# Attention of the second layer: maxima and key-major products interleaved bank by bank, the weighing split, the division moved by one head

## The chip, the core and the metric

The kernel runs on one core of one Trainium2 chip. Times are device microseconds (us) from start to end of one execution. A tensor engine (PE) multiplies matrices into eight banks of accumulation memory (PSUM); a vector engine (DVE), a scalar engine (ACT) and GpSimd (POOL) do the rest, and SyncE (SP) issues transfers. Each engine has its own instruction stream, in the order of the program, and they meet at semaphores.

## What is computed

Two transformer layers over 4 batches of 256 queries and 512 keys, width 128. The part that matters here is the attention of the second layer, with 16 heads of width 8:

```
scores = jnp.einsum('bhsd,bhtd->bhst', qh, kh) / math.sqrt(D_K)
scores = jnp.where(mask == 0, jnp.float32(-1000000000.0), scores)
attn = jax.nn.softmax(scores, axis=-1)
out = jnp.einsum('bhst,bhtd->bhsd', attn, vh)
```

After it come the output product, a layer norm, and a mixture of 8 experts in which each token goes to one.

## The kernel before, in words

The 16 heads of 4 batches make 64 heads, taken in 16 units `u` of four heads `j` = 0 to 3. For each head PE forms the scores twice. Query-major (`scores_q`, L1226): two products of 128 x 512, one for each half of the queries, each into a PSUM bank of its own; DVE takes each query's maximum from them (`maxima`, L977) and frees the bank. These run six heads ahead (`LEAD`), so that the maxima of a unit are ready before its weights are formed. Key-major (`scores_k`): two banks for a head, each first loaded with the mask (L1288, 512 columns) and then added to by two products of 256 columns (L1293); ACT takes the exponential of both banks in one instruction (L716).

After the maxima of a unit's last head (which come at j = 1, because of the lead) DVE writes the negative maxima in two bfloat16 parts (`minus_maximum`, L999 and L1001). PE turns them (`turn_max`, L1318, at j = 2), and ACT copies them into the operand of the key-major products (L700).

The weights of unit u-1 are multiplied with the values while unit u is in work (`weigh`, L1307, 32 instructions). In the kernel before this follows the key-major products of j = 1. ACT copies the result (L707), PE turns it to token-major at j = 3 (`turn_out`, L1091, job `O`), and DVE divides by the sums of the weights (`normalise`, L1037 and L1040): `O` of unit u-2 is divided at j = 0 of unit u.

PSUM places are named. `A` and `M` are one bank each, shared by many jobs in one order that is written out beforehand (`jobs_in_order`). A job may start only when all earlier jobs of its place are emptied: `claim` makes PE wait for the semaphore `place_free_A` or `place_free_M`. `O` and `X` (the turned maxima) lie in `M`.

Work of other stages is spread between the heads by a table, `BESIDE1[(u, j)]`. The entries at (u, 1) that PE does and that lie in place `M` are, for u = 2, 3, 4, 5, 6, 8, 9, 12, 13 and 15: Q, kk, fm, oT, Q, pos, oT, pos, oT, pos. In each step (u, j) the table's work stands last.

Of the kernel before, what the change touches and what calls it, by code (L numbers as in the profile page):

```python
# [12 lines left out]
P = 128  # L13
B, SQ, SK, D = 4, 256, 512, 128
QT, KT = SQ // P, SK // P
# [6 lines left out]
GH = 4  # L22
GROUPS = H1 // GH
UNITS = B * GROUPS
MROWS = 2 * GH
R = MROWS + ROWS
# [73 lines left out]
LEAD = 6  # L100
# [28 lines left out]
def experts_parts():  # L129
    return [(s, part) for s in range(-2, STEPS + 1) for part in range(3)]  # L130
# [6 lines left out]
def scores_at(u):  # L137
    return (u + 4, u + 5) if u % 2 == 0 and u + 4 < N0 else ()


def jobs_in_order():

    jobs = [("lnT0", "A"), ("k0_0", "M"), ("q0", "A")] + [(f"S{v}", f"S{v}") for v in range(4)]
    jobs += [("lnT1", "A"), ("k0_1", "M"), ("q1", "A")]
    for u in range(SLOTS):
        jobs += [(f"S{v}", f"S{v % 4}") for v in scores_at(u)]
        jobs += [(f"{n}{b}", PLACE[n]) for n, b in EARLY0[u] if n in PLACE]
        if u < N0:
            jobs.append((f"T{u}", f"T{u % 2}"))
        jobs += [(f"{n}{b}", PLACE[n].replace("T", f"T{(u + 1) % 2}")) for n, b in LATE0[u] if n in PLACE]  # L150
        jobs += [(f"QS{n}", f"S{n % 4}") for n in range(*FIRST_Q.get(u, (0, 0)))]
    jobs.append(("X0", "M"))
    for u in range(UNITS):
        for j in range(GH):
            if j == 1 and u >= 1:
                jobs.append((f"W{u - 1}", "A"))
            if j == 2 and u + 1 < UNITS:
                jobs.append((f"X{u + 1}", "M"))
            if j == 3 and u >= 1:
                jobs.append((f"O{u - 1}", "M"))  # L160
            jobs += [(f"{n}{b}", MOVED.get((n, b), PLACE[n])) for n, b in BESIDE1.get((u, j), []) if n in PLACE]
    jobs += [(f"W{UNITS - 1}", "A"), (f"O{UNITS - 1}", "M")]
    for at in experts_parts():
        jobs += [(f"{n}{b}", "M") for n, b in BESIDE2.get(at, []) if n in PLACE]
    return jobs
# [9 lines left out]


JOBS, JOBS_AT = placed(jobs_in_order())


# [17 lines left out]
def build(nc, x_d, ctxT_d, m0_d, m1_d, m1k_d, w_d, moe_d, c_d, sel_d, out_d):  # L197
# [4 lines left out]
    with ExitStack() as ctx:  # L202
        def sb(name, shape, dt=F32):
            return ctx.enter_context(nc.sbuf_tensor(name, shape, dt))[:]

        def sem(name):
            return ctx.enter_context(nc.semaphore(name))

        ps = ctx.enter_context(nc.psum_tensor("banks", [P, 8, 512], F32))[:]
# [10 lines left out]
        m1kb = sb("mask1_bias_by_key", [P, B * KT, SQ], BF16)  # L220
# [6 lines left out]
        identB = sb("ident_bf", [P, P], BF16)  # L227
# [37 lines left out]
        kst = k_raw.bitcast(BF16)  # L265
        qst = q_raw.bitcast(BF16)
# [54 lines left out]
        sq_ready, sq_used = sem("score_q_ready"), sem("score_q_used")  # L321
        negmax1 = sem("negmax1")
        st_ready, exp1 = sem("score_k_ready"), sem("exp1")
# [17 lines left out]
        def half(job):  # L341
            return bank(job)[:, 0:SQ]
# [18 lines left out]
        def copied(eng, job):  # L361

            k, before = JOBS[job]
            eng.wait_ge(free[k], before + 1)
# [402 lines left out]
        def _(dve):  # L767
# [226 lines left out]
            def minus_maximum(u):  # L994

                par = u % 2
                if u >= 2:
                    arrived(dve, f"X{u - 2}")
                v.tensor_scalar(nm1[:, par, :, 0, :], mx1[:, par, :, :], -1.0, None, ALU.mult).then_inc(nm_hi, 1)  # L999
                dve.wait_ge(nm_hi, u + 1)  # L1000
                v.scalar_tensor_tensor(nm1[:, par, :, 1, :], mx1[:, par, :, :], -1.0, nm1[:, par, :, 0, :],  # L1001
                                       ALU.mult, ALU.subtract).then_inc(negmax1, 1)
# [3 lines left out]
            for t in range(QT):  # L1006
                c = slice(t * SK, (t + 1) * SK)
# [15 lines left out]
            def maxima(h):  # L1023

                u, j = h // GH, h % GH
                if u % 4 == 0:
                    dve.wait_ge(m1_conv, u // 4 + 1)
                for q in range(QT):
                    dve.wait_ge(sq_ready, 2 * (h - LEAD) + q + 1)
                    maximum(u, j, q, ps[:, 4 + q, :]).then_inc(sq_used, 1)  # L1030
# [14 lines left out]
            for u in range(UNITS):  # L1045
                for j in range(GH):
                    h = GH * u + j + LEAD
                    if h < GH * UNITS:
                        maxima(h)
                    if h % GH == GH - 1 and h < GH * UNITS:  # L1050
                        dve.wait_ge(sq_used, 2 * (h - LEAD + 1))
                        minus_maximum(h // GH)
                    if j == 0 and u >= 2:
                        normalise(u - 2)
                    for kind, b in BESIDE1.get((u, j), []):
                        beside(kind, b)
# [29 lines left out]
        def _(pe):  # L1086
            m = nc.tensor
# [136 lines left out]
            def score_q(u, j, q, out):  # L1224

                return m.matmul(out, qst[0:R, (u * GH + j) * SQ + q * P:(u * GH + j) * SQ + (q + 1) * P],  # L1226
                                kst[0:R, (u * GH + j) * SK:(u * GH + j + 1) * SK], start=True, stop=True)

            def batch_in(b):

                pe.wait_ge(k_in[b], 32)
                pe.wait_ge(q_in[b], 64)
# [25 lines left out]
                    claim(pe, f"QS{n}")  # L1258
                    filled(score_q(n // 8, n % 8 // 2, n % 2, bank(f"QS{n}")), f"QS{n}")

            def scores_q(h):

                u, j = h // GH, h % GH
                if u % 4 == 0 and j == 0:
                    batch_in(u // 4)
                for q in range(QT):
                    n = 2 * (h - LEAD) + q
                    if n >= 2:
                        pe.wait_ge(sq_used, n - 1)
                    else:  # L1270
                        copied(pe, ("K", "V")[q] + str(B - 1))
                    score_q(u, j, q, ps[:, 4 + q, :]).then_inc(sq_ready, 1)

            def scores_k(u, j):

                b, n = u // 4, 4 * u + j
                if j == 0:
                    copied(pe, f"X{u}")
                if u % 4 == 0 and j == 0:
                    pe.wait_ge(m1k_conv, b + 1)  # L1280
                if n >= 2:
                    pe.wait_ge(exp1, n - 1)
                else:
                    for c in range(2):
                        copied(pe, f"QS{2 * LEAD - 4 + 2 * n + c}")
                first = 2 * (j % 2)
                for c in range(2):
                    m.matmul(ps[:, first + c, :], identB, m1kb[:, b * KT + 2 * c:b * KT + 2 * c + 2, :].rearrange("p t q -> p (t q)"),  # L1288
                             start=True, stop=False, skip_group_check=True)
                for c in range(2):  # L1290
                    for t in range(2):
                        k = (u * GH + j) * SK + (2 * c + t) * P
                        last = m.matmul(ps[:, first + c, t * SQ:(t + 1) * SQ], kst[0:R, k:k + P],  # L1293
                                        qst[0:R, (u * GH + j) * SQ:(u * GH + j + 1) * SQ], start=False, stop=True, skip_group_check=True)
                last.then_inc(st_ready, 1)

            def weigh(u, half_of_keys):

                b = u // 4
                if half_of_keys == 0:  # L1300
                    claim(pe, f"W{u}")
                    pe.wait_ge(exp1, 4 * (u + 1))
                    if u % 4 == 0:
                        copied(pe, f"V{b}")
                for t in range(2 * half_of_keys, 2 * half_of_keys + 2):
                    for j in range(GH):
                        last = m.matmul(half(f"W{u}")[32 * j:32 * j + VW, :], v1[:, b * KT + t, u % 4 * GH + j, :], pt[:, u % 2, j, t, :],  # L1307
                                        start=t == 0, stop=t == KT - 1)
                if half_of_keys == 1:
                    filled(last, f"W{u}")  # L1310
# [16 lines left out]
            turn_max(0)  # L1327
            for u in range(UNITS):
                for j in range(GH):
                    if GH * u + j + LEAD < GH * UNITS:  # L1330
                        scores_q(GH * u + j + LEAD)
                    scores_k(u, j)
                    if j == 1 and u >= 1:
                        weigh(u - 1, 0)
                        weigh(u - 1, 1)
                    if j == 2 and u + 1 < UNITS:
                        turn_max(u + 1)
                    if j == 3 and u >= 1:
                        turn_out(u - 1)
                    for kind, b in BESIDE1.get((u, j), []):  # L1340
                        beside(kind, b)
# [151 lines left out]
```

## Time and profile before

| what | value |
|---|---|
| time, median of 3 runs (lowest to highest) | 290.79 us (290.58 to 290.86) |
| the profiled execution: its own time | 292.32 us |
| its span, first to last instruction | 290.5 us |
| busy, share of span: PE, DVE, ACT, POOL | 87%, 64%, 49%, 32% |
| granted clock of PE, mean | 0.974 |

The span is what the trace shows; the time has some 1.8 us around it in the profiled execution. An engine's busy share is an average over all stages. The 16 units of the second layer's attention fill about 144 us, from 85 to 229 us.

### The profile page before, as it was taken

How to read it: one execution, taken by the hardware profiler on the slowest of the kernel's cores; microseconds unless marked ns; L12 is line 12 of the kernel's file. 1: busy time of each engine (PE TensorE's matmuls, PEld its weight loads, DVE VectorE, ACT ScalarE, POOL GpSimd, SP SyncE). 2: the span in 40 equal slices, each digit the busy share in tenths (PEclk: the TensorE clock that was granted, in tenths of full speed). 3: DMA queues.
4: the chain of work that ended last, by engine and by line, in shares of the span. 5: the costliest groups of instructions: out<-in, count | busy, mean ns of one | idle time of the engine just before them, and what ended most of it. 6: DMA issues, size and time to landing. Idle time of an engine off the chain costs nothing.

```text
span 290.5 us, 5618 instructions
## 1 busy us (share of the span) xinstructions
PE 253.1 (87%) x1920; PEld 140.1 (48%) x1920; DVE 186.8 (64%) x659; ACT 143.8 (49%) x273; POOL 92.2 (32%) x108
## 2 busy tenths in 40 slices
PE   0799999698498999999999999999999888959991
PEld 0345657366254445454544445454445444535550
DVE  3190975957989867678778868759684247714440
ACT  1177475425125576646656467565567433414440
POOL 2542593611602500003120021101135531677533
PEclk9999999969899999999999999999999999979999
DMA  6990356332273769630000999911105772569400
GB/s 175 401 429 36 100 139 156 81 99 72 75 174 98 165 223 320 177 93 0 0 2 28 302 398 345 259 21 66 39 0 175 255 292 85 149 194 338 161 20 7
DMA packets 20811, 44.67 MB, mean 154 GB/s; under 512 B 1670, under 2 KB 15757, under 8 KB 19824
## 3 DMA queue, kind: packets, MB, share of 16 engines
q1 hardware_dynamic: 9296, 30.63, 33.2%
q10 hardware_dynamic: 9824, 10.00, 11.9%
q0 software_dynamic: 1664, 3.69, 3.6%
q8 instruction: 16, 0.26, 0.4%
q14 instruction: 11, 0.09, 0.1%
HBM read 30.90 MB, written 13.93 MB: 154 GB/s over the span
## 4 chain that ended last, share of the span: by engine, by line
PE 43%; DVE 10%; ACT 8%; issue 4%; DMA 3%; POOL 1%; POOLq 0%; DVEq 0%
PE banks L1307 10%; DVE scores_unused L977 7%; PE banks L1226 6%; PE banks L1293 6%; PE banks L1288 6%; PE banks L1372 5%; ACT p_region L716 4%; ACT q_region L700 3%; PE banks L1091 2%; PE banks L1399 2%; DMA q_region<-binned_dram,mask_bias 2%; DMA binned_dram<-token_rows,mask_bias 1%; PE banks L1097 1%; PE banks L1388 1%; PE banks L1379 1%
## 5 line engine op out<-in xcount | busy, mean ns | idle before, releaser
L977 DVE CUSTOM_DVE_ANT_0 scores_unused<-banks,mask_bias 128x512 bf16<-128x512 f32 x128 | 82.9, 687 | 20.9 <-PE banks L1226 20.1
L716 ACT ACTIVATE p_region<-banks 128x1024 f32<-128x1024 f32 x64 | 65.1, 1020 | 41.7 <-PE banks L1293 41.7
L487 POOL TENSOR_TENSOR ln_rstd<-ln_var_eps,minus_half 128x2 f32<-128x2 f32 x16 | 12.2, 764 | 116.7 <-DVE ln_var_eps L785 116.7
L1226 PE MATMUL banks<-k_region,q_region 80*128 80x512 bf16 x128 | 42.6, 390 | 3.5 <-DVE max L977 2.3
L1288 PE MATMUL banks<-mask_bias_by_key,ident_bf 128*128 128x512 bf16 x128 | 38.2, 379 | 0.6 <-ACT q_region L700 0.6
L1293 PE MATMUL banks<-q_region,k_region 80*128 80x256 bf16 x256 | 38.5, 272 | 0.0
L1293 PEld LDWEIGHTS banks<-q_region,k_region 80*128 80x128 bf16 x256 | 24.7, 96 | 17.0
L1307 PE MATMUL banks<-p_region,values 128*9 128x256 f32 x512 | 30.6, 380 | 0.0
L1372 PE MATMUL banks<-k_region,q_region 128*64 x64 | 22.7, 479 | 1.5 <-ACT q_region L747 0.8
L1373 PE MATMUL banks<-k_region,q_region 128*64 128x352 f32 x64 | 22.8, 480 | 0.0
L569 POOL DMA_INDIRECT binned_dram<-token_rows,mask_bias x8 | 8.2, 1022 | 45.7 <-issue 45.7
L1226 PEld LDWEIGHTS banks<-k_region,q_region 80*128 80x128 bf16 x128 | 12.1, 100 | 18.1 <-DVE max L977 13.0
L603 POOL DMA_INDIRECT out_dram<-q_region x16 | 16.0, 997 | 14.2 <-DVE q_region L1076 10.7
L742 ACT ACTIVATE q_region<-banks 128x352 f32<-128x352 f32 x16 | 7.4, 463 | 26.1 <-PE banks L1373 26.1
L1064 DVE SCALAR_TENSOR_TENSOR q_region<-q_region,banks 128x352 f32<-128x352 f32 x16 | 8.3, 520 | 17.5 <-ACT q_region L742 17.5
L1307 PEld LDWEIGHTS banks<-p_region,values 128*9 128x9 f32 x512 | 12.5, 90 | 13.4 <-issue 3.2
L577 POOL DMA_INDIRECT q_region<-binned_dram,mask_bias x16 | 15.6, 973 | 9.0 <-issue 4.3
L1288 PEld LDWEIGHTS banks<-mask_bias_by_key,ident_bf 128*128 128x128 bf16 x128 | 12.3, 99 | 11.6 <-ACT q_region L700 1.1
L1091 PE MATMUL banks<-constants,token_rows 128*128 128x128 f32 x32 | 7.1, 304 | 12.3 <-DVE token_rows L791 12.3
L700 ACT ACTIVATE q_region<-banks 8x1024 bf16<-8x1024 bf16 x16 | 16.0, 997 | 0.7 <-PE banks L1318 0.7
L1399 PE MATMUL banks<-k_region,q_region 128*64 (+1 forms) x96 | 14.6, 290 | 0.6 <-DVE q_region L1076 0.6
L1400 PE MATMUL banks<-k_region,q_region 128*64 128x128 f32 (+1 forms) x96 | 14.6, 290 | 0.0
(146 smaller groups left out, 439.8 us busy)
## 6 DMA issues: line engine op xcount, KB each, us to landing
binned_dram<-ctx_region ACTq DMA_DIRECT2D x2, 4626.0 KB, 24.5
k_region<-experts_dram SPq DMA_DIRECT2D x17, 544.0 KB, 4.3
k_region<-k_parts_dram SPq DMA_DIRECT2D x4, 1152.0 KB
k_region<-experts_dram SPq DMA_DIRECT2D x1, 3808.0 KB, 18.0
q_region<-q_parts_dram SPq DMA_DIRECT2D x12, 192.0 KB
k_region<-mask1k_dram SPq DMA_DIRECT2D x1, 2048.0 KB, 12.1
k_region<-mask_dram SPq DMA_DIRECT2D x1, 2048.0 KB, 16.4
k_parts_dram<-q_region SPq DMA_DIRECT2D x4, 384.0 KB, 2.8
```

Of the source, the lines that this page charges most:

```text
L577: g.indirect_dma_start(gin[:, s, :], None, bins_d[ph], bass.IndirectOffsetOnAxis(ap=row_at[:, s:s + 1], axis=0))\
L603: g.indirect_dma_start(out_d, bass.IndirectOffsetOnAxis(ap=gin[:, s - 1, 2 * D:ROW].bitcast(U32), axis=0), yo[:, (s - 1) % YBUFS, :], None ...
L700: emptied(a.activation(dst, src.unsqueeze(1).broadcast_to([MROWS, GH, SQ]), ACT.Copy), f"X{u}")
L716: a.activation(pt[:, u % 2, j, :, :].rearrange("p (c t) q -> p c (t q)", c=2), ps[:, c:c + 2, :], ACT.Exp, scale=float(D1) ** -0.5).then_i ...
L977: return v.tensor_tensor_reduce(out=junk[:, q, :], in0=scores, in1=m1b[:, QT * (u // 4) + q, :], scale=1.0, scalar=-3e38, op0=ALU.add, op1 ...
L1226: return m.matmul(out, qst[0:R, (u * GH + j) * SQ + q * P:(u * GH + j) * SQ + (q + 1) * P], kst[0:R, (u * GH + j) * SK:(u * GH + j + 1) * ...
L1288: m.matmul(ps[:, first + c, :], identB, m1kb[:, b * KT + 2 * c:b * KT + 2 * c + 2, :].rearrange("p t q -> p (t q)"), start=True, stop=Fals ...
L1293: last = m.matmul(ps[:, first + c, t * SQ:(t + 1) * SQ], kst[0:R, k:k + P], qst[0:R, (u * GH + j) * SQ:(u * GH + j + 1) * SQ], start=False ...
L1307: last = m.matmul(half(f"W{u}")[32 * j:32 * j + VW, :], v1[:, b * KT + t, u % 4 * GH + j, :], pt[:, u % 2, j, t, :], start=t == 0, stop=t ...
L1372: m.matmul(ps[0:HALF, 4 + k - 2 * nxt, 0:I], ginT[:, nxt, 0:HALF], first, start=True, stop=True)
L1373: last = m.matmul(ps[HALF:P, 4 + k - 2 * nxt, 0:I], ginT[:, nxt, HALF:P], second, start=True, stop=True)
L1399: m.matmul(ps[0:HALF, 6, 0:P], hT[0:rows, nxt, c - HALF:c], first[0:rows], start=n == 0, stop=n == 2)
```

## The change

Four things change, all in the loop over units. (1) A head's two query-major and two key-major banks are issued in turn (Q0, K0, Q1, K1 at j = 0 and 3; Q0, K0, K1, Q1 at j = 1) instead of Q0, Q1 and then the masks and products of both key-major banks. (2) `weigh` of unit u-1 stands at the start of j = 2 in two halves with Q0 of that head between them, and Q1 behind them. (3) The job list has `W` at j = 2, in the same way. (4) `normalise` is called at j = 1 instead of j = 0.

```diff
-            if j == 1 and u >= 1:
+            if j == 2 and u >= 1:
                 jobs.append((f"W{u - 1}", "A"))
...
-                    if j == 0 and u >= 2:
+                    if j == 1 and u >= 2:
                         normalise(u - 2)
...
-            def scores_q(h):
+            def scores_q(h, q):
...
-            def scores_k(u, j):
+            def scores_k(u, j, c):
...
-                    if GH * u + j + LEAD < GH * UNITS:
-                        scores_q(GH * u + j + LEAD)
-                    scores_k(u, j)
-                    if j == 1 and u >= 1:
+                    h = GH * u + j + LEAD
+                    if j == 2 and u >= 1:
                         weigh(u - 1, 0)
+                    scores_q(h, 0)
+                    if j == 2 and u >= 1:
                         weigh(u - 1, 1)
+                        scores_q(h, 1)
+                        scores_k(u, j, 0)
+                        scores_k(u, j, 1)
+                    elif j == 1:
+                        scores_k(u, j, 0)
+                        scores_k(u, j, 1)
+                        scores_q(h, 1)
+                    else:
+                        scores_k(u, j, 0)
+                        scores_q(h, 1)
+                        scores_k(u, j, 1)
                     if j == 2 and u + 1 < UNITS:
                         turn_max(u + 1)
```

The lines L1288, L1293, L1307 and L1318 become L1287, L1291, L1306 and L1317.

PE's stream in unit 5 of the kernel before, from the products of j = 1 to the query-major products of j = 2; L1091 is the job oT of `BESIDE1[(5, 1)]`:

```order
L1226 MATMUL banks<-k_region,q_region 128x512 [waits score_q_used] x2
L1288 MATMUL banks<-mask_bias_by_key,ident_bf 128x512 [waits exp1]
L1288 MATMUL banks<-mask_bias_by_key,ident_bf 128x512
L1293 MATMUL banks<-q_region,k_region 128x256 x4
L1307 MATMUL banks<-p_region,values 9x256 [waits place_free_T1,exp1,place_free_A]
L1307 MATMUL banks<-p_region,values 9x256 x15
L1091 MATMUL banks<-constants,ctx_region 128x128 [waits place_free_M]
L1091 MATMUL banks<-constants,ctx_region 128x128
L1226 MATMUL banks<-k_region,q_region 128x512 [waits score_q_used] x2
```

The same place in the changed kernel, up to the second half of the weighing:

```order
L1226 MATMUL banks<-k_region,q_region 128x512 [waits score_q_used]
L1287 MATMUL banks<-mask_bias_by_key,ident_bf 128x512 [waits exp1]
L1291 MATMUL banks<-q_region,k_region 128x256 x2
L1287 MATMUL banks<-mask_bias_by_key,ident_bf 128x512
L1291 MATMUL banks<-q_region,k_region 128x256 x2
L1226 MATMUL banks<-k_region,q_region 128x512 [waits score_q_used]
L1091 MATMUL banks<-constants,ctx_region 128x128 [waits place_free_M]
L1091 MATMUL banks<-constants,ctx_region 128x128
L1306 MATMUL banks<-p_region,values 9x256 [waits place_free_T1,exp1,place_free_A]
L1306 MATMUL banks<-p_region,values 9x256 x7
L1226 MATMUL banks<-k_region,q_region 128x512 [waits score_q_used]
L1306 MATMUL banks<-p_region,values 9x256 x8
```

The table's job, which waits for `place_free_M`, stood behind the weighing and now stands ahead of it, right behind the second query-major product of j = 1.

DVE's stream in the same unit, as a difference (- is before, + the changed kernel); L840 and L780 are the table's work at (5, 0), L999 and L1001 come behind the maxima of j = 1:

```order
-L1037 RECIPROCAL inv_sum<-banks 128x8 [waits place_full_M]
-L1040 TENSOR_TENSOR ctx_region<-banks,inv_sum 128x2x32 [waits inv_sum1_done]
 L840 SCALAR_TENSOR_TENSOR token_rows<-gate,token_rows 128x2x128 [waits place_free_A]
 L780 BN_STATS ln_stats<-token_rows 128x6 [waits dve_step]
@@ -313,4 +311,6 @@
 L999 TENSOR_SCALAR neg_max_parts<-max 128x2x4 [waits place_full_M,score_q_used]
 L1001 SCALAR_TENSOR_TENSOR neg_max_parts<-max,neg_max_parts 128x2x4 [waits neg_max1_high]
+L1037 RECIPROCAL inv_sum<-banks 128x8 [waits place_full_M]
+L1040 TENSOR_TENSOR ctx_region<-banks,inv_sum 128x2x32 [waits inv_sum1_done]
```

The division, whose last instruction empties `O` and so frees place `M`, moved from behind the maxima of j = 0 to behind the maxima and the negative maxima of j = 1.

## Rows read from the trace of the kernel before

**Rows 1.** The page: the chain that ended last, by engine.

```profile
PE 43%; DVE 10%; ACT 8%; issue 4%; DMA 3%; POOL 1%; POOLq 0%; DVEq 0%
```

**Rows 2.** Waits from 88 to 218 us: total us, times, longest us.

```profile
PEld banks L1226 <- DVE max L977: 13.0, 29, 1.1
PEld banks L1091 <- ACT q_region L700: 4.3, 9, 0.7
```

**Rows 3.** Timeline of unit 9, PE and DVE: start, duration, engine, line.

```profile
168.66 0.60 PE L1226 MATMUL banks<-k_region,q_region 80*128 80x512 bf16 x2
169.53 0.60 PE L1293 MATMUL banks<-q_region,k_region 80*128 80x256 bf16 x4
169.97 0.87 PE L1226 MATMUL banks<-k_region,q_region 80*128 80x512 bf16 x2
171.11 0.60 PE L1293 MATMUL banks<-q_region,k_region 80*128 80x256 bf16 x4
171.64 1.92 PE L1307 MATMUL banks<-p_region,values 128*9 128x256 f32 x32
...
169.08 0.69 DVE L977 CUSTOM_DVE_ANT_0 scores_unused<-banks,mask_bias 128x512 bf16<-128x512 f32 x1 [0.83 <-PE banks L1226]
...
171.29 0.69 DVE L977 CUSTOM_DVE_ANT_0 scores_unused<-banks,mask_bias 128x512 bf16<-128x512 f32 x1
172.23 0.17 DVE L1001 SCALAR_TENSOR_TENSOR neg_max_parts<-max,neg_max_parts 128x8 bf16<-128x8 f32 x1
```

**Rows 4.** Timeline of unit 5, PE and DVE.

```profile
131.99 0.76 PE L1226 MATMUL banks<-k_region,q_region 80*128 80x512 bf16 x2
133.63 0.20 DVE L1037 RECIPROCAL inv_sum<-banks 128x8 f32<-128x8 f32 x1
133.87 0.23 DVE L1040 TENSOR_TENSOR ctx_region<-banks,inv_sum 128x64 f32<-128x64 f32 x1
134.01 0.41 DVE L840 SCALAR_TENSOR_TENSOR token_rows<-gate,token_rows 128x256 f32<-128x256 f32 x1
134.97 1.92 PE L1307 MATMUL banks<-p_region,values 128*9 128x256 f32 x32
135.95 0.69 DVE L977 CUSTOM_DVE_ANT_0 scores_unused<-banks,mask_bias 128x512 bf16<-128x512 f32 x1
136.81 0.44 PE L1091 MATMUL banks<-constants,ctx_region 128*128 128x128 f32 x2
136.88 0.17 DVE L1001 SCALAR_TENSOR_TENSOR neg_max_parts<-max,neg_max_parts 128x8 bf16<-128x8 f32 x1
```

**Rows 5.** Timeline of units 3, 6 and 8: weighing begins, negative maxima end.

```profile
116.40 1.92 PE L1307 MATMUL banks<-p_region,values 128*9 128x256 f32 x32
118.44 0.17 DVE L1001 SCALAR_TENSOR_TENSOR neg_max_parts<-max,neg_max_parts 128x8 bf16<-128x8 f32 x1
144.66 1.92 PE L1307 MATMUL banks<-p_region,values 128*9 128x256 f32 x32
146.12 0.17 DVE L1001 SCALAR_TENSOR_TENSOR neg_max_parts<-max,neg_max_parts 128x8 bf16<-128x8 f32 x1
162.98 1.91 PE L1307 MATMUL banks<-p_region,values 128*9 128x256 f32 x32
164.86 0.17 DVE L1001 SCALAR_TENSOR_TENSOR neg_max_parts<-max,neg_max_parts 128x8 bf16<-128x8 f32 x1
```

**Rows 6.** The chain that ended last, unit 10: start, us, what.

```profile
179.27 0.43 PE banks L1226 x2
...
182.42 0.54 PE banks L1226 x2
```

**Rows 7.** Timeline about PE's longest wait before the units.

```profile
77.21 0.45 PE L1091 MATMUL banks<-constants,token_rows 128*128 128x128 f32 x2 [3.73 <-DVE token_rows L791]
```

**Rows 8.** Stretches: length, busy us of PE, PEld, DVE, ACT, POOL (instructions), granted clock, DMA.

```profile
77.50:80.80 3.30, 3.30 (x12) 1.55 (x11) 2.70 (x10) 0.38 (x1) 0.63 (x3) 0.50 0.95 223
...
88.00:220.00 132.00, 126.74 (x1047) 64.52 (x1046) 101.80 (x380) 78.90 (x97) 19.35 (x24) 1.00 0.46 139
```

More of the change, by code:

```diff
@@ L1259, in _ @@
                     filled(score_q(n // 8, n % 8 // 2, n % 2, bank(f"QS{n}")), f"QS{n}")
-            def scores_q(h):
+            def scores_q(h, q):
                 u, j = h // GH, h % GH
-                if u % 4 == 0 and j == 0:
+                if h >= GH * UNITS:
+                    return
+                if u % 4 == 0 and j == 0 and q == 0:
                     batch_in(u // 4)
[L1266 to L1272, printed above, removed]
@@ L1274, in scores_k @@
-            def scores_k(u, j):
+                n = 2 * (h - LEAD) + q
+                if n >= 2:
+                    pe.wait_ge(sq_used, n - 1)
+                else:
+                    copied(pe, ("K", "V")[q] + str(B - 1))
+                score_q(u, j, q, ps[:, 4 + q, :]).then_inc(sq_ready, 1)
+            def scores_k(u, j, c):
                 b, n = u // 4, 4 * u + j
-                if j == 0:
+                if j == 0 and c == 0:
                     copied(pe, f"X{u}")
-                if u % 4 == 0 and j == 0:
+                if u % 4 == 0 and j == 0 and c == 0:
@@ L1280, in scores_k @@
                     pe.wait_ge(m1k_conv, b + 1)
-                if n >= 2:
+                if n < 2:
+                    copied(pe, f"QS{2 * LEAD - 4 + 2 * n + c}")
+                elif c == 0:
                     pe.wait_ge(exp1, n - 1)
[L1283 to L1295, printed above, removed]
+                out = ps[:, 2 * (j % 2) + c, :]
+                m.matmul(out, identB, m1kb[:, b * KT + 2 * c:b * KT + 2 * c + 2, :].rearrange("p t q -> p (t q)"),
+                         start=True, stop=False, skip_group_check=True)
@@ L1297, in weigh @@
+                for t in range(2):
+                    k = (u * GH + j) * SK + (2 * c + t) * P
+                    last = m.matmul(out[:, t * SQ:(t + 1) * SQ], kst[0:R, k:k + P],
+                                    qst[0:R, (u * GH + j) * SQ:(u * GH + j + 1) * SQ], start=False, stop=True, skip_group_check=True)
+                if c == 1:
+                    last.then_inc(st_ready, 1)
             def weigh(u, half_of_keys):
@@ L1329, in _ @@
                 for j in range(GH):
-                    if GH * u + j + LEAD < GH * UNITS:
-                        scores_q(GH * u + j + LEAD)
-                    scores_k(u, j)
-                    if j == 1 and u >= 1:
+                    h = GH * u + j + LEAD
+                    if j == 2 and u >= 1:
                         weigh(u - 1, 0)
+                    scores_q(h, 0)
+                    if j == 2 and u >= 1:
                         weigh(u - 1, 1)
+                        scores_q(h, 1)
[5 more added lines that the diff above has]
+                        scores_q(h, 1)
+                    else:
+                        scores_k(u, j, 0)
+                        scores_q(h, 1)
+                        scores_k(u, j, 1)
                     if j == 2 and u + 1 < UNITS:
```

## The prediction

> **What bounds the kernel now.** I read the page's chain first: PE holds 43% of it, DVE 10%, ACT 8% [rows 1]. The change touches only the 16 units of the second layer's attention, so the next view is the table of stretches: from 88 to 220 us PE is busy 126.74 of 132 us at full clock [rows 8]. A busy PE need not be an advancing PE, so the third view is the waits. PE's weight loads for the query-major products waited 29 times for DVE's maxima, 13.0 us in all, and those for turning the output 9 times for ACT's copy of the maxima, 4.3 us [rows 2]. These sums count from the end of the last load, while earlier products still run; they are upper bounds.
>
> How much a unit really loses is read from the timeline of unit 9 [rows 3]. The query products of j = 0 start at 168.66, those of j = 1 at 169.97: a head takes 1.31 us where nothing waits. From there to the weighing it takes 1.67 us. One part of that is the step from key-major products to the weighing, 0.53 us from start to start (171.11 to 171.64) against 0.44 (169.53 to 169.97) before a query product: 0.09. The rest, 0.27 us, is the wait for DVE to empty the second query bank (its pair of products shows 0.87 us instead of 0.60). So PE is the bound, DVE runs close behind it, and a unit loses about 0.3 us where j = 0 goes over into j = 1. The weighing starts 2.98 us after the unit's first query product.
>
> **The change part by part.**
>
> *Alternating the banks* adds no instruction. A query product is placed between two key-major banks, so DVE gets its second bank 0.65 us after its first instead of back to back, and both are emptied in time. Gain: the 0.27 us above, which I round to 0.3 a unit. At j = 3 nothing is gained: PE there waits afterwards for ACT's exponential and copy of j = 2 [rows 2], whose start the change doesn't move. The gain can't be above 13.0 us for the stage, and can be nothing.
>
> *Weighing in two pieces* adds a step from weighing to query product and one from query product to weighing. The first costs 0.11 us (a pair of query products takes 0.54 us in the chain behind a weighing, 0.43 elsewhere [rows 6]), the second by the nearest row the 0.09 above. 0.2 us in the 13 units that have a query product left at j = 2 (units 1 to 13): 2.6 us. Below it is nothing, if the load of the next weights hides the steps; above it 0.3 a unit, as the weighing now also follows another job in nine units.
>
> *The job list* moves W in place A behind the table's jobs of j = 1; none of these lies in A, so it costs nothing.
>
> *The division moved to j = 1* has to be read together with the table. In nine units with maxima left (2, 3, 4, 5, 6, 8, 9, 12, 13) PE's first instruction behind the products of j = 1 is now a job in place M. It may start when `O` of two units before is emptied, and that is what the last instruction of the division does. Before, the division stood a head earlier and the weighing covered it: in unit 5 it ended at 134.10, and oT started at 136.81 [rows 4]. Now DVE must first take both maxima of j = 1, the second of which PE has only just issued, then write the negative maxima, then divide; and behind the waiting job stand the weighing and all of j = 2. The cover is gone, and each step of this lies on PE's path.
>
> Its cost where DVE waits for PE, by unit 9 [rows 3], with s the start of the first query product. Of a head's 1.31 us a pair of query products is 0.43 [rows 6], so 0.22 for one and 0.88 for the key-major banks. Q1 of j = 1 starts at s + 1.31 + 0.22 + 0.88 = s + 2.41. Its maximum starts 0.42 later (168.66 to 169.08): s + 2.83. From the start of the second maximum to the end of the negative maxima are 1.11 us (171.29 to 172.40): s + 3.94. The division takes 0.47 (133.63 to 134.10 [rows 4]): s + 4.41. For the handover to PE I add 0.1, my estimate from the gaps of some 0.1 us between DVE's rows and the next. The job starts at s + 4.5; the weighing, which held that place, started at s + 2.98. The job's own length counts in both orders. 1.5 us in each of units 2, 4, 9 and 13: 6.0 us. (Unit 4 has one 0.4 us piece more on DVE, which fits ahead of the second maximum.)
>
> Its cost where DVE has table work at j = 0 (units 3, 5, 6, 8, 12). In unit 5 DVE stands still nowhere between 133.63 and the end of the negative maxima at 137.05 [rows 4]. The changed order does the same instructions with the division last, so the division ends at that same 137.05, and the job starts 0.1 later: 2.18 us behind the old start of the weighing, 134.97. In the same way [rows 5]: unit 3, 118.61 + 0.1 - 116.40 = 2.31; unit 6, 146.29 + 0.1 - 144.66 = 1.73; unit 8, 165.03 + 0.1 - 162.98 = 2.15, and unit 12 repeats unit 8 to 0.01 us. Together 10.5 us. The gain of alternating is already in these nine differences, since they are taken against the old weighing; it remains for units 1, 7, 10, 11 and 14: 5 x 0.3 = 1.5 us. Unit 15 has a job there too, but no maxima are left at that point, and the division comes at once.
>
> **The sum.** 6.0 + 10.5 + 2.6 - 1.5 = 17.6 us. Nothing behind j = 1 gives it back: ACT's wait starts at the end of the key-major products of j = 2, which moved as a whole, and the expert stage begins from the end of this one. The profiled execution would go from 292.32 to 309.9 and its span from 290.5 to 308.1; the median of the runs lies 1.5 us below that execution, so the median becomes 290.8 + 17.6 = 308.4.
>
> **The clock of PE.** The nine stalls leave PE without work for 1.8 us (4.5 - 2 x 1.31, units 2, 4, 9, 13) to some 2.5 us. In the trace a wait of 3.73 us before 77.21 [rows 7] was followed by a stretch of 3.3 us at a granted clock of 0.50, the 1.2 GHz level, while from 88 to 220 us, with no wait for DVE over 1.1 us [rows 2], it stayed at 1.00 [rows 8]. The new stalls lie between the two. I count no fall in the sum; each fall would cost half of such a stretch, 1.65 us. [...]
>
> **The rivals.**
>
> *Stalls with falls of the clock.* What speaks for it is the fall at 77 us; against it, that the new stalls are shorter, with dense work around. Two to four falls give 312 to 315 us, nine 323.
>
> *A smaller stall.* If the four shorter stalls cost nothing because I misjudge when the second maximum is ready, 6.0 us go: 302. If the handover and the two steps of the weighing are free as well, 3.5 more: 299.
>
> *Faster: place M does not hold PE.* If the division ends before PE has issued Q1 of j = 1, alternating alone remains: 14 units x 0.3 = 4.2 us of gain, less 2.6, gives 289.2; with all 13.0 us of waits gone, 280. It decides at the moment when the division's end falls ahead of s + 2.6; by the rows it falls at s + 4.4, and DVE has its maxima of j = 1 in front of it. Little speaks for it.
>
> *No change:* gain and stalls cancel only if the stalls shrink to a tenth.
>
> **How the numbers follow.** I give the forecast (303 to 311.5) 0.72, falls of the clock (311.5 and above) 0.16, the smaller stall (292 to 303) 0.07, faster 0.04, no change 0.01. The range from 302 to 314 leaves out the fast cases, the smaller half of the small stalls and the cases with more than three falls, together under 2 in 10. A measurement of this kernel tells about 0.2% from no change. Slower holds the first three: 0.95.
>
> **What would show it.** In the changed trace PE's job at (u, 1) should wait for DVE's L1040 in nine units, with 1.8 to 2.8 us between the end of j = 1 and that job; L1306 should start right behind it; the waits of L1226 for DVE should nearly vanish; DVE should show the division right behind L1001. The prediction is wrong if these jobs start without a wait, if the units without such a job (7, 10, 11) get longer too, or if the granted clock falls below 1.00 between 88 and 235 us.

## The result, and the profile after

The changed kernel takes 319.57 us (median of 10 runs, 315.97 to 320.27) against 292.04 (10 runs, 290.58 to 292.65): 1.094 times as long, interval 1.090 to 1.098. The forecast was 308.4 with a range from 302 to 314. The direction and the place were right; the size was not. The profiled execution takes 318.44 us with a span of 316.6, which is 26.1 more than before; the numbers below are of that span. The medians lie 27.5 us apart, 1.4 more than the spans: eight of the ten runs show a mean granted clock of 0.939 to 0.944, the profiled one 0.948, so those eight spent more time at half clock than the trace below shows; where in the kernel is not known. In the experiments a median is over all runs of a kernel, and a ratio over its fast runs alone (two of ten were slow in e2, one of nine in e4).

The waits of PE in the units of the changed kernel (total us, times, longest us):

```profile
PE banks L1091 <- DVE ctx_region L1040: 5.8, 3, 2.5
PE banks L1199 <- DVE ctx_region L1040: 4.7, 2, 2.4
PE banks L1179 <- DVE ctx_region L1040: 3.6, 2, 2.0
PE banks L1157 <- DVE ctx_region L1040: 2.6, 1, 2.6
...
PE banks L1175 <- DVE ctx_region L1040: 1.6, 1, 1.6
PE banks L1226 <- DVE max L977: 1.5, 3, 0.9
```

Nine waits for the second instruction of the division, 18.3 us in all. In the kernel before nothing waited for it. They are oT, pos, Q, kk and fm, the table's nine jobs in place M. (PE's busy row is modelled to each product's end, so the time in which nothing is issued is some 0.2 us longer each.)

Unit 9 in the timeline of the changed kernel, which answers to [rows 3]: the first query product, the last of j = 1, the maximum, the end of the negative maxima, the division, the table's job and the weighing:

```profile
188.44 0.38 PE L1226 MATMUL banks<-k_region,q_region 80*128 80x512 bf16 x1
...
190.85 0.38 PE L1226 MATMUL banks<-k_region,q_region 80*128 80x512 bf16 x1
191.27 0.69 DVE L977 CUSTOM_DVE_ANT_0 scores_unused<-banks,mask_bias 128x512 bf16<-128x512 f32 x1 [0.39 <-PE banks L1226]
...
192.20 0.17 DVE L1001 SCALAR_TENSOR_TENSOR neg_max_parts<-max,neg_max_parts 128x8 bf16<-128x8 f32 x1
...
192.52 0.23 DVE L1040 TENSOR_TENSOR ctx_region<-banks,inv_sum 128x64 f32<-128x64 f32 x1
192.90 0.41 PE L1091 MATMUL banks<-constants,ctx_region 128*128 128x128 f32 x2 [1.67 <-DVE ctx_region L1040]
193.24 1.05 PE L1306 MATMUL banks<-p_region,values 128*9 128x256 f32 x16
```

From 188.44 on: Q1 is issued at 2.41, its maximum starts at 2.83, the job at 4.46. The forecast had 2.41, 2.83 and 4.5.

Unit 5, which answers to [rows 4], where DVE has table work first:

```profile
141.75 0.38 PE L1226 MATMUL banks<-k_region,q_region 80*128 80x512 bf16 x1
...
144.15 0.38 PE L1226 MATMUL banks<-k_region,q_region 80*128 80x512 bf16 x1
144.77 0.69 DVE L977 CUSTOM_DVE_ANT_0 scores_unused<-banks,mask_bias 128x512 bf16<-128x512 f32 x1
...
146.62 0.22 DVE L1040 TENSOR_TENSOR ctx_region<-banks,inv_sum 128x64 f32<-128x64 f32 x1
147.00 0.43 PE L1091 MATMUL banks<-constants,ctx_region 128*128 128x128 f32 x2 [2.47 <-DVE ctx_region L1040]
147.36 1.90 PE L1306 MATMUL banks<-p_region,values 128*9 128x256 f32 x16
```

The last product of j = 1 starts at 144.15, and PE stands from its end to 147.00, while DVE, without a gap to speak of, works off what was hidden under the weighing before. The last row shows something new: this half of a weighing takes 1.90 us, that of unit 9 takes 1.05.

The stretches of the changed kernel (length, busy us, granted clock, DMA), which answer to [rows 8]:

```profile
109.80:113.00 3.20, 3.20 (x33) 0.74 (x22) 0.94 (x3) 0.00 (x0) 0.00 (x0) 0.50 1.10 320
123.50:126.70 3.20, 3.20 (x27) 0.74 (x29) 0.35 (x1) 0.38 (x1) 0.00 (x0) 0.50 0.39 102
147.40:150.60 3.20, 3.20 (x30) 0.85 (x33) 0.70 (x2) 0.38 (x1) 0.64 (x1) 0.50 0.00 0
161.00:164.20 3.20, 3.20 (x29) 0.91 (x25) 1.12 (x3) 0.00 (x0) 0.00 (x0) 0.50 0.02 5
164.40:222.20 57.80, 50.02 (x417) 24.95 (x413) 40.55 (x151) 32.52 (x39) 4.49 (x5) 1.00 0.54 178
222.50:225.70 3.20, 3.20 (x33) 0.76 (x23) 1.01 (x4) 0.00 (x0) 1.79 (x2) 0.50 0.11 41
```

Five times PE runs at 0.50 of its clock, the 1.2 GHz level. Each of these stretches begins just behind one of the nine waits and lies on the weighing. Before, the clock was 1.00 from 88 to 220 us.

A ruler for single units: ACT copies the turned maxima (L700) once a unit, so the time from one copy to the next is a unit's period, and each period holds the heads j = 0 and 1 of one unit. The table has what each period is longer than in the kernel before (us), from the starts of the 16 copies in the two timelines, beside the forecast with its 0.2 us for the split; the last column is an experiment below.

| unit | forecast | changed kernel | with fillers (e3) |
|---|---|---|---|
| 2 | 1.7 | 3.30 | 1.72 |
| 3 | 2.5 | 4.11 | 2.60 |
| 4 | 1.7 | 1.72 | 1.71 |
| 5 | 2.4 | 4.10 | 2.59 |
| 6 | 1.9 | 3.60 | 2.03 |
| 8 | 2.4 | 2.47 | 2.47 |
| 9 | 1.7 | 1.78 | 1.78 |
| 12 | 2.4 | 4.06 | 2.48 |
| 13 | 1.7 | 1.78 | 1.78 |
| 0, 1, 7, 10, 11, 14 together | -0.7 | -0.75 | -0.75 |
| the stage, first copy to last | 17.6 | 26.1 | 18.4 |

### The profile page after: what moved, and what is told of

It reads as the page before. It is cut to its first block, busy times and chain, and to the rows that moved or that the text cites. A ratio compares the mean times of both kernels' runs of the same rounds, so it can differ in the third digit from the quotient of the medians.

```text
span 316.6 us, 5616 instructions
## 1 busy us (share of the span) xinstructions
PE 262.2 (83%) x1920; PEld 140.8 (44%) x1920; DVE 188.9 (60%) x659; ACT 144.0 (45%) x273; POOL 92.1 (29%) x108
## 4 chain that ended last, share of the span: by engine, by line
PE 42%; DVE 12%; ACT 7%; issue 6%; DMA 1%; POOL 1%; POOLq 0%; DVEq 0%
PE banks L1306 12%; PE banks L1226 6%; DVE scores_unused L977 6%; PE banks L1291 5%; PE banks L1287 5%; PE banks L1382 4%; ACT p_region L716 4%; ACT q_region L700 3%; PE banks L1091 2%; PE banks L1409 2%; DMA q_region<-binned_dram,mask_bias 1%; PE banks L1097 1%; PE banks L1398 1%; POOL out_dram L603 1%; PE banks L1389 1%
## 5 line engine op out<-in xcount | busy, mean ns | idle before, releaser
L977 DVE CUSTOM_DVE_ANT_0 scores_unused<-banks,mask_bias 128x512 bf16<-128x512 f32 x128 | 84.9, 689 | 45.6 <-PE banks L1226 44.9
L1226 PE MATMUL banks<-k_region,q_region 80*128 80x512 bf16 x128 | 49.4, 398 | 1.6 <-DVE max L977 1.5
L1287 PE MATMUL banks<-mask_bias_by_key,ident_bf 128*128 128x512 bf16 x128 | 48.7, 380 | 0.8 <-ACT q_region L700 0.8
L1291 PE MATMUL banks<-q_region,k_region 80*128 80x256 bf16 x256 | 48.9, 271 | 0.0
L1306 PE MATMUL banks<-p_region,values 128*9 128x256 f32 x512 | 39.5, 439 | 0.0
L1291 PEld LDWEIGHTS banks<-q_region,k_region 80*128 80x128 bf16 x256 | 25.1, 98 | 26.2
L707 ACT ACTIVATE ctx_region<-banks 128x256 f32<-128x256 f32 x16 | 6.1, 383 | 45.2 <-PE banks L1306 45.2
L1383 PE MATMUL banks<-k_region,q_region 128*64 128x352 f32 x64 | 22.1, 468 | 0.0
L1226 PEld LDWEIGHTS banks<-k_region,q_region 80*128 80x128 bf16 x128 | 12.7, 99 | 20.6 <-issue 10.0
L1306 PEld LDWEIGHTS banks<-p_region,values 128*9 128x9 f32 x512 | 12.2, 97 | 17.8 <-issue 12.0
L1091 PE MATMUL banks<-constants,token_rows 128*128 128x128 f32 x32 | 7.4, 316 | 12.3 <-DVE token_rows L791 12.3
L1091 PE MATMUL banks<-constants,ctx_region 128*128 128x128 f32 x40 | 8.5, 294 | 9.4 <-DVE ctx_region L1040 5.8
L700 ACT ACTIVATE q_region<-banks 8x1024 bf16<-8x1024 bf16 x16 | 16.0, 997 | 0.7 <-PE banks L1317 0.7
```

The lines of the kernel that those rows point to most:

```text
L700: emptied(a.activation(dst, src.unsqueeze(1).broadcast_to([MROWS, GH, SQ]), ACT.Copy), f"X{u}")
L977: return v.tensor_tensor_reduce(out=junk[:, q, :], in0=scores, in1=m1b[:, QT * (u // 4) + q, :], scale=1.0, scalar=-3e38, op0=ALU.add, op1 ...
L1091: last = m.transpose(bank(job)[:, t * P:(t + 1) * P], src(t), ident)
L1287: m.matmul(out, identB, m1kb[:, b * KT + 2 * c:b * KT + 2 * c + 2, :].rearrange("p t q -> p (t q)"), start=True, stop=False, skip_group_ch ...
L1291: last = m.matmul(out[:, t * SQ:(t + 1) * SQ], kst[0:R, k:k + P], qst[0:R, (u * GH + j) * SQ:(u * GH + j + 1) * SQ], start=False, stop=Tru ...
L1383: last = m.matmul(ps[HALF:P, 4 + k - 2 * nxt, 0:I], ginT[:, nxt, HALF:P], second, start=True, stop=True)
```

## Experiments

The theory after the result: nine times PE waits in place M for a division that moved behind the maxima of j = 1, as forecast, and five of these waits let the clock fall. The first rival: PE's own order, the alternation and the split, is what costs. The second: the time beyond 17.6 us has some other cause, and the clock falls in its shade. All ratios are to the kernel before on the same chip.

**e1: the division back at j = 0.**

```diff
-                    if j == 1 and u >= 2:
+                    if j == 0 and u >= 2:
                         normalise(u - 2)
```

> The changed kernel with the division called at j = 0 again; alternation, split weighing and the table's jobs ahead of the weighing stay. Theory (PE's job in place M waits for the division behind the maxima of j = 1): the division now ends some 2.2 us after the unit's first query product, before PE asks for place M at 2.6, so the nine waits go and with them the falls of the clock. What is left is 14 x 0.3 us gained by alternating and 2.6 us paid for the split: 1 to 2 us below the kernel before, ratio 0.99 to 1.00. Rival (the order of PE's own work, alternation and split, is what costs): stays above 1.06.

Measured: 292.27 us, ratio 1.0035 (1.0006 to 1.0063). One line takes away nearly the whole loss, and no stretch at half clock is left in the stage (the clock is 1.00 from 81 to 258 us). The ratio lies a little above what was expected. Stage: +0.3 us, of which units 8 and 12 have +0.88 and +0.75. The timeline in unit 8 says why:

```profile
162.37 0.36 DVE L912 TENSOR_SCALAR mask_bias<-mask_bias 128x8 bf16<-128x8 f32 x2
...
162.84 0.17 PE L1199 MATMUL banks<-mask_bias,tri_bf 128*128 128x16 bf16 x1 [0.65 <-issue]
163.12 1.05 PE L1306 MATMUL banks<-p_region,values 128*9 128x256 f32 x16
```

The job pos reads the one-hot rows (which expert each token goes to) that DVE's work of (8, 0) writes with L912, until 162.73. Behind the weighing it never waited for that; ahead of it, it does, even with the division out of the way. So standing ahead of the weighing has a price of its own.

**e2: PE's table jobs of j = 1 behind the weighing.** The division stays at j = 1.

```diff
                         weigh(u - 1, 1)
+                        for kind, b in BESIDE1.get((u, 1), []):
+                            beside(kind, b)
                         scores_q(h, 1)
...
-                    for kind, b in BESIDE1.get((u, j), []):
+                    for kind, b in BESIDE1.get((u, j), []) if j != 1 or u < 1 else []:
                         beside(kind, b)
```

> The changed kernel with PE's table jobs of j = 1 behind the second half of the weighing; the division stays at j = 1. Theory: the weighing (1.85 us with its query product) covers the division again. PE reaches the job some 4.9 us after the unit's first query product, the division ends at 4.4 where DVE waits for PE (no stall) and at about 5.3 in the five units with table work on DVE (0.4 us each): between 2 us below and 1 us above the kernel before, ratio 0.992 to 1.004. Rival (the later division delays DVE itself, or the split is what costs): above 1.05.

Measured: 290.70 us, ratio 0.9952 (0.9910 to 0.9993); the stage is 0.45 us shorter than before, and no product waits for the division any more. The loss is undone from its other end, with alternation, split and the later division all in place.

**e3: eight products of filler in each of the nine stalls.**

```diff
+                    if j == 1 and u in (2, 3, 4, 5, 6, 8, 9, 12, 13):
+                        claim(pe, f"W{u - 1}")
+                        for k in range(8):
+                            m.matmul(bank(f"W{u - 1}"), identB, m1kb[:, 0:2, :].rearrange("p t q -> p (t q)"), start=True, stop=True,
+                                     skip_group_check=True)
                     for kind, b in BESIDE1.get((u, j), []):
                         beside(kind, b)
```

> The changed kernel with eight products of 128x512 (0.216 us each, 1.7 us together, into place A, results not used) ahead of the waiting job in the nine units. They lie inside the stalls of 1.8 to 2.5 us and leave their length alone. Theory (five of the stalls turned PE's clock to half): no fall between 88 and 250 us, five times 1.65 us less, some 18 us above the kernel before, ratio 1.06. Rival (the time beyond 17.6 us has another cause, the clock falls being in its shade): still 26 to 28 us above, ratio 1.09, or more by the fillers' 15 us.

Measured: 309.12 us, ratio 1.060 (1.055 to 1.065). More work, and by the medians 10 us faster than the changed kernel. The stretch of the stage:

```profile
88.00:240.00 152.00, 143.54 (x1111) 71.66 (x1125) 104.45 (x382) 80.98 (x98) 19.80 (x25) 1.00 0.39 120
```

The clock is 1.00 throughout. In the table above, the four units in which the clock had not fallen stay where they were (1.71, 2.47, 1.78, 1.78), and the other five come down by 1.5 to 1.6 us each, 7.7 us together. What is left is 18.4 us: stalls, split and alternation at full clock. The second rival is out.

**e9: four products of filler instead of eight** (`range(4)` in the lines above).

> As e3_filler, but with four products in place of eight, so that 0.9 us of each stall is filled and 0.9 to 1.7 us of it are left. If what is left is too little to lower the clock: as e3_filler, ratio 1.06. If a stall of this length still lowers it: one or more falls of 1.65 us between 88 and 250 us, up to 1.09.

Measured: 310.25 us, ratio 1.065 (1.059 to 1.072). The stage grows by 18.4 us, as with eight, at full clock, although waits for the division of up to 1.7 us are left behind the four products:

```profile
88.00:242.00 154.00, 137.87 (x1086) 69.40 (x1100) 105.44 (x384) 81.84 (x100) 20.43 (x25) 1.00 0.42 119
```

Half of the filling is enough.

**e4: alternation alone, on the kernel before.** `scores_q(h, q)` and `scores_k(u, j, c)` as in the changed kernel; weighing, job list and division as before.

```diff
-                    if GH * u + j + LEAD < GH * UNITS:
-                        scores_q(GH * u + j + LEAD)
-                    scores_k(u, j)
+                    for c in range(2):
+                        scores_q(GH * u + j + LEAD, c)
+                        scores_k(u, j, c)
```

> The kernel before with the banks in turn (Q0, K0, Q1, K1 in every head) and nothing else of the change. Theory: each unit saves the 0.3 us that PE waited for the second query bank at the step from j = 0 to j = 1, 4 us in all: ratio 0.985 to 0.99. Rival (the waits for DVE hide behind ACT's copy of the maxima): no change, 0.998 to 1.002. If the alternation is itself the cost of the change: above 1.01.

Measured: 287.61 us, ratio 0.9846 (0.9799 to 0.9892). It is faster than both kernels, the fastest of this study. Units 2 to 14 are shorter by 0.25 to 0.39 us each and the stage by 4.3. The waits answer to [rows 2]:

```profile
PEld banks L1091 <- ACT q_region L700: 4.9, 9, 0.7
...
PEld banks L1226 <- DVE max L977: 3.3, 6, 1.1
```

The waits for the maxima went from 29 to 6, those for ACT's copy stayed. The alternation is a gain, of the size forecast. (The changed kernel has K0, K1, Q1 at j = 1; e1 and e2 hold that order and the split, without the loss.) The first rival is out.

**e5: the division alone at j = 1, on the kernel before.**

```diff
-                    if j == 0 and u >= 2:
+                    if j == 1 and u >= 2:
                         normalise(u - 2)
```

> The kernel before with the division called at j = 1 and nothing else. Theory: the table's jobs still stand behind the weighing (1.84 us), so the later division is covered in the four units where DVE waits for PE, and sticks out by 0.3 to 0.45 us in units 3, 5, 8 and 12: 1 to 1.5 us more, ratio 1.002 to 1.006. Rival (the division's place alone makes the cost): above 1.04.

Measured: 294.41 us, ratio 1.010 (1.005 to 1.015). Inside the units the expectation holds to a tenth: unit 3 +0.41, unit 5 +0.36, units 8 and 12 +0.27, all others 0.0, 1.3 us together. The ratio is higher than that; in the profiled execution the first copy comes 0.96 us later and the part behind the last 0.27, where no instruction differs. What these are stays open; the lower end of the interval is within 0.3 us of the stage's own 1.3 us.

**e6: e1 with the weighing in one piece.**

```diff
                     if j == 2 and u >= 1:
                         weigh(u - 1, 0)
+                    if j == 2 and u >= 1:
+                        weigh(u - 1, 1)
                     scores_q(h, 0)
                     if j == 2 and u >= 1:
-                        weigh(u - 1, 1)
                         scores_q(h, 1)
```

> As e1_division_back, but the weighing in one piece at the start of j = 2, with both query products of that head behind it. If a step from weighing to query product and back costs 0.2 us in 13 units, it is 2.6 us faster than e1_division_back: ratio to the kernel before 0.993 to 0.997. If the load of the next weights hides the steps, or if the early product saves DVE time that counts: like e1_division_back, 1.002 to 1.006.

Measured: 289.56 us, ratio 0.9951 (0.9915 to 0.9987). The stage is 3.2 us shorter than before, 3.5 shorter than e1; units 1 to 13 give 0.22 to 0.46 each. The timeline of unit 10, first split (e1), then whole (e6):

```profile
180.44 1.05 PE L1306 MATMUL banks<-p_region,values 128*9 128x256 f32 x16
181.51 0.38 PE L1226 MATMUL banks<-k_region,q_region 80*128 80x512 bf16 x1
181.81 1.05 PE L1306 MATMUL banks<-p_region,values 128*9 128x256 f32 x16
182.80 0.39 PE L1226 MATMUL banks<-k_region,q_region 80*128 80x512 bf16 x1
```

```profile
178.32 1.91 PE L1306 MATMUL banks<-p_region,values 128*9 128x256 f32 x32
180.17 0.60 PE L1226 MATMUL banks<-k_region,q_region 80*128 80x512 bf16 x2
```

Split, the weighing and its query product take 2.36 us (180.44 to 182.80); whole, 1.85 and 0.22 for the product, 2.07. The split costs 0.29 here.

**e8: the weighing whole at the start of j = 2, so that the table's jobs stand ahead of it, and the division at j = 1; no alternation, no split.**

```diff
+                    if j == 2 and u >= 1:
+                        weigh(u - 1, 0)
+                        weigh(u - 1, 1)
                     if GH * u + j + LEAD < GH * UNITS:
                         scores_q(GH * u + j + LEAD)
                     scores_k(u, j)
-                    if j == 1 and u >= 1:
-                        weigh(u - 1, 0)
-                        weigh(u - 1, 1)
```

The job list and the division are as in the changed kernel.

> The kernel before with the weighing whole at the start of j = 2, so that the table's jobs of j = 1 stand ahead of it, and the division at j = 1; the banks not alternated, the weighing not split. Theory: nine stalls, in the five units with table work on DVE as long as in the changed kernel (10.5 us), in the other four about 1.0 us instead of 1.5, since the second query product is not last: 14 us, and 2 to 5 falls of the clock of 1.65 us each: ratio 1.05 to 1.08. Rival (the stall needs the alternation, which issues the second query product last): below 1.01.

Measured: 314.69 us, ratio 1.083 (1.076 to 1.090), just above the 1.05 to 1.08 expected. Units 2, 4, 9 and 13 grow by 1.0 to 1.25 us, unit 8 by 2.19, units 3, 5, 6 and 12 by 3.4 to 3.9 with a fall of the clock in each (0.50 in 119.7 to 122.9, 143.6 to 146.8, 157.3 to 160.5 and 218.7 to 221.9 us); units 0, 1, 7, 10, 11 and 14 by nothing. These two moves together make 21.5 of the 26.1 us; neither does so alone (e1, e5).

## Why the prediction was wrong, step by step

The mechanism of the stalls was right, and their prices nearly so. *The division moved to j = 1, DVE waiting for PE*: 1.5 us a unit and 0.2 for the split forecast, 1.71 to 1.78 measured at full clock (units 2, 4, 9 and 13 of e3). *With table work on DVE*: 2.51, 2.38, 1.93, 2.35 and 2.35 with the split forecast for units 3, 5, 6, 8 and 12; 2.60, 2.59, 2.03, 2.47 and 2.48 measured. *Alternating*: 4.2 us alone forecast, 4.3 measured (e4). *The job list* cost nothing that shows; no run sets it apart.

*Weighing in two pieces* was a little too small: 0.2 us in 13 units, 2.6 us; e6 against e1 shows 3.5 in these units, 0.27 each, inside the bound of 0.3 on average, with 0.46 in unit 5 and 0.36 in unit 8 above it.

The step that failed is the sentence "I count no fall in the sum". Stalls, split and alternation come to 18.4 us by e3, against 17.6 forecast; the five falls add 7.7, and 18.4 + 7.7 is the 26.1 that the trace shows. (The measured median lies 11.2 us above the forecast one: 8.5 are this, 1.3 the median of the kernel before, 292.04 and not 290.8, and 1.4 the part of the medians that the spans don't show.) The forecast priced a fall at 1.65 us (measured 1.5 to 1.6) and had a rival with two to four of them, up to 315 us, at 0.16. It gave that rival too little: it set the stalls of 1.8 to 2.5 us between waits of up to 1.1 us without a fall and one of 3.73 with one, and chose the lower. The trace of the kernel before had a nearer row, ahead of the units, that the forecast left out:

```profile
56.75 0.47 PE L1091 MATMUL banks<-constants,token_rows 128*128 128x128 f32 x2 [1.32 <-DVE token_rows L791]
```

```profile
53.50:57.00 3.50, 1.66 (x13) 1.18 (x11) 3.43 (x9) 1.00 (x4) 2.83 (x4) 0.99 0.21 47
57.00:63.80 6.80, 6.24 (x23) 3.30 (x22) 3.93 (x10) 1.95 (x5) 2.04 (x3) 0.50 0.31 96
```

There a wait of 1.32 us, shorter than any of the nine, was followed by 6.8 us at half clock. The work around it was sparser (PE busy 1.66 of the 3.5 us before), so it doesn't tell that the stalls must bring falls; it does tell that 3.73 us is not the shortest wait with one. Five falls at the forecast's own price make some 317 us; the range ended at three.

The Trainium skill's page "TensorE: Matmul & The Clock Gate", section "HAM oscillation — how this bites in real kernels", describes a loop in which every burst of products starts at half rate, behind waits of some 3 to 5 us. The nine waits here were shorter, 1.57 to 2.56 us, and five of them were followed by half clock.

Of the signs that the forecast named, the nine waits, the weighing right behind the job and the division behind L1001 came; so did one sign of being wrong, a clock below 1.00 in the units. The waits of L1226 for DVE did not nearly vanish: PE's weight loads still waited 16 times, 8.2 us in all, against 29 and 13.0. The units without such a job (7, 10, 11) got no longer.

The rival "faster: place M does not hold PE" named the right point of decision: e1 brings the division's end ahead of PE's request, and the loss is gone.

## What to carry to other kernels

When a consumer is moved ahead of the work that used to stand between it and its producer, look for everything that the work covered: here it was a bank's release, and behind it a second thing covered (the one-hot rows of e1) that nobody had listed. An edit that frees a shared place is judged by the next job in that place, not by the next use of its data. Five of the nine new idle times of PE here, 1.57 to 2.56 us long in an otherwise dense stage, were followed by a fall of the clock. Price such an idle time twice: the wait itself, and a fall behind it as a likely case, not as a remote one.

## What the hardware showed that was not expected

A wait of PE's busy row of 1.58 us (unit 2) was followed by half clock, while waits of 2.35 (unit 8) and 1.67 us (units 9 and 13) were not:

```profile
108.83 0.70 PE L1179 MATMUL banks<-normed_T,weights 128*128 128x256 f32 x2 [1.58 <-DVE ctx_region L1040]
...
182.45 0.18 PE L1199 MATMUL banks<-mask_bias,tri_bf 128*128 128x16 bf16 x1 [2.35 <-DVE ctx_region L1040]
```

So the length alone doesn't decide; what else does is left open. Four cheap products in the wait, 0.9 us of work, kept the clock up in all nine places.

The cost of going over from the weighing to bfloat16 products and back, 0.22 to 0.30 us for a round trip in eleven of thirteen units (e1 against e6), is more than the gaps between the rows of the kernel before had suggested (0.2).
